# A GRU stage with a PSUM bank for each gate, reset's products first and the update gate's input products late

**Profiler page.** The page is one execution under the profiler, slowest core; times in us unless marked ns, Lnnn a source line. Parts: engine busy times, 40 slices in busy tenths (PEclk is TensorE's granted clock), DMA queues, the critical chain, the costliest instruction groups (busy, mean ns, idle before and its releaser), DMA issues.

```text
span 413.2 us, 14035 instructions
## 1 busy us (share of the span) xinstructions
PE 377.3 (91%) x5664; PEld 271.9 (66%) x5664; DVE 324.8 (79%) x691; ACT 204.2 (49%) x378; POOL 231.0 (56%) x184
## 2 busy tenths in 40 slices
PE   8777788889996999999999999999997978999995
PEld 3655567765654566666665665666666676888884
DVE  2444444446799999999999999999999876978886
ACT  1346666647776166165273471661656334344332
POOL 9335666665899659859859679499693000000000
PEclk9999999999999999999999999999999889999999
DMA  7940000002010100301201102001000000000000
GB/s 235 442 186 0 0 2 1 0 2 103 2 53 2 52 0 0 102 0 32 69 0 60 41 0 76 25 0 51 2 2 0 2 2 3 1 27 8 18 25 25
DMA packets 5974, 17.06 MB, mean 41 GB/s; under 512 B 960, under 2 KB 2368, under 8 KB 5568
## 3 DMA queue, kind: packets, MB, share of 16 engines
q1 hardware_dynamic: 5808, 16.49, 11.5%
q10 hardware_dynamic: 144, 0.26, 0.2%
HBM read 15.70 MB, written 1.05 MB: 41 GB/s over the span
## 4 chain that ended last, share of the span: by engine, by line
PE 69%; DVE 18%; ACT 5%; issue 3%; DMA 2%; POOL 0%; SPq 0%; DVEq 0%; POOLq 0%
PE ps_qk L352 9%; PE ps_qk L353 9%; PE ps_qk L354 9%; PE ps_o L477 7%; PE ps_s L461 6%; PE ps_o L375 5%; PE ps_o L352 5%; PE ps_o L353 5%; PE ps_o L354 5%; PE ps_s L352 3%; PE ps_s L353 3%; PE ps_s L354 3%; DVE p_bd L903 2%; DMA w_gru<-w_hh_dram 2%; DVE stateT L851 2%
## 5 line engine op out<-in xcount | busy, mean ns | idle before, releaser
L1143 POOL TENSOR_TENSOR arena<-arena 128x1024 f32<-128x1024 f32 x32 | 75.3, 2364 | 42.1 <-DVE arena L870 42.0
L677 ACT COPY k_bd<-arena 32x1024 f32<-32x1024 f32 x64 | 66.8, 1044 | 7.1 <-POOL arena L1143 6.3
L352 PE MATMUL ps_qk<-hs_hi,w_lo 128*128 128x512 f16 (+2 forms) x184 | 53.2, 316 | 0.9 <-POOL hs_lo L1121 0.9
L353 PE MATMUL ps_qk<-hs_lo,w_hi 128*128 128x512 f16 (+2 forms) x184 | 53.0, 314 | 0.0
L354 PE MATMUL ps_qk<-hs_hi,w_hi 128*128 128x512 f16 (+2 forms) x184 | 53.0, 314 | 0.0
L903 DVE STREAM_TRANSPOSE p_bd<-soft 32x512 f32<-32x512 f32 x64 | 44.9, 702 | 1.0
L866 DVE TENSOR_TENSOR arena<-ps_qk,tab 128x1024 f32<-128x1024 f32 x30 | 36.6, 1218 | 6.9 <-PE ps_qk L354 6.9
L477 PE MATMUL ps_o<-p_bd,v_s 128*64 128x128 f32 x512 | 33.1, 285 | 5.0 <-DVE o_lo L914 4.2
L375 PE MATMUL ps_o<-w_gru,stateT 128*32 128x128 f32 x512 | 20.6, 278 | 17.8 <-DVE stateT L851 17.2
L832 DVE SCALAR_TENSOR_TENSOR cand<-reset,ps_o 128x64 f32<-128x64 f32 x32 | 7.1, 220 | 37.8 <-ACT reset L636 37.8
L694 ACT COPY v_s<-ps_o 128x512 f32<-128x512 f32 x32 | 18.8, 586 | 36.4 <-PE ps_o L354 36.4
(11 more groups left out here) (138 smaller groups left out, 979.1 us busy)
## 6 DMA issues: line engine op xcount, KB each, us to landing
raw_qk<-w_qk_dram SPq DMA_DIRECT2D x6, 512.0 KB, 3.3
arena<-w_first_dram SPq DMA_DIRECT2D x1, 2520.0 KB, 16.1
arena<-w_first_dram SPq DMA_DIRECT2D x1, 2100.0 KB, 20.5
raw_v<-w_v_dram SPq DMA_DIRECT2D x7, 256.0 KB, 2.5
raw_o<-w_o_dram SPq DMA_DIRECT2D x7, 256.0 KB, 2.6
w_gru<-w_conv_dram SPq DMA_DIRECT2D x1, 1024.0 KB, 4.8
out_dram<-arena SPq DMA_DIRECT2D x4, 256.0 KB, 2.2
w_gru<-w_ih_dram SPq DMA_DIRECT2D x1, 768.0 KB, 6.8
```

Source lines behind the costliest of these rows:

```text
L352: pe.matmul(ps, a_lo, b_hi, start=first, stop=False)
L353: pe.matmul(ps, a_hi, b_lo, start=False, stop=False)
L677: last = nc.scalar.copy(k_bd[rows, :, half * BH:(half + 1) * BH, h, :], k_s[rows, :, half * BH:(half + 1) * BH, :])
L1143: nc.gpsimd.tensor_tensor(into, both[:, 0], both[:, 1], ALU.add).then_inc(qk_rotated, 1)
```

**Old kernel.**

| what | value |
|---|---|
| time, median of 3 | 414.36 us (413.93 to 415.25) |
| profiled execution: time, span | 414.99 us, 413.2 us |
| TensorE, weight loads, VectorE busy | 91%, 66%, 79% |
| ScalarE, GpSimd busy | 49%, 56% |
| L395, 24 warming products | 1.20 to 9.05 us |
| state products waiting for the turned state, 13 to 95 us | 17.2 us in 30 waits, at most 0.8 us |
| `w_ih`, `w_hh` from issue to landing | 6.8 us, 8.0 us |
| last state products of the GRU after | 92.56 us |

**Computes.**

```python
def cell(h, x):
    gi = x @ W_ih + b_ih
    gh = h @ W_hh + b_hh
    i_r, i_z, i_n = jnp.split(gi, 3, axis=-1)
    h_r, h_z, h_n = jnp.split(gh, 3, axis=-1)
    r = jax.nn.sigmoid(i_r + h_r)
    z = jax.nn.sigmoid(i_z + h_z)
    n = jnp.tanh(i_n + r * h_n)
    h_new = (1.0 - z) * n + z * h
    return (h_new, h_new)
...
x = x + _L0_attn_ref(_L0_cond_ref(cond_2048, x, L0_cond_W_ih, ...), L0_attn_Wq, ...)
x = x + _L0_ffn_ref(_L0_cond2_ref(x, cond_2048[:, None, :], L0_cond2_b), ...)
```

**Patch.** Each of r and z has one PSUM bank for all steps, n has one for each parity. The state's products come in the order r, n, z in three groups of 64 columns with a semaphore each; before, r and n were one group of 128 columns. The biases and input products of r and n stand ahead, then the chunk of projections if any, then a wait for the previous step's `fresh`, then z's bias and input products, then the state's products. The candidate stays in SBUF. VectorE's wait for `kept_ready` ahead of `state` is gone; a wait for `cand_gates` is new. The initial state and a shorter first part of x (4 steps, not 8) go to ScalarE's queue; SyncE's queue begins with the two weights and waits for them before the large loads. Warming products are 18, not 24. The loop starts at step 0, four last steps are unrolled, and the chunk of steps 24 to 27 is projected one step later. The bias tile has one plane and is split by two ScalarE operations and one of VectorE, in place of three of VectorE.

```diff
-X_FIRST = 2 * A_SPLIT + 2
-WARM = 24
+X_FIRST = 4
+WARM = 18
...
+        gate_r, gate_z, update = ps_s[:, 0, 0:CW], ps_s[:, 1, 0:CW], ps_s[:, 1, CW:2 * CW]
+        bias_n = bias16[:, :].rearrange("p (a n c) -> p a n c", a=2, n=2)[:, :, 0, :]
+        def gate_n(u):
+            return ps_o[:, u, 0:2 * CW].rearrange("p (a c) -> p a c", a=2)
...
-            sp.dma_start(state[:, :], h0).then_inc(h0_loaded, 16)
-            sp.dma_start(xT[:, :, 0:X_FIRST, :], x_t[:, :, 0:X_FIRST, :]).then_inc(x_first_loaded, 16)
             sp.dma_start(wih, w_ih).then_inc(wih_loaded, 16)
             sp.dma_start(whh, w_hh).then_inc(whh_loaded, 16)
+            sp.wait_ge(whh_loaded, 16)
...
-            def gru_step(t, u, first=False):
-                pe.matmul(ps_o[:, u, 0:3 * CW], ones16[:, :], bias16[:, 0:3 * CW], start=True, stop=False, skip_group_check=True)
-                pe.matmul(ps_s[:, u, 0:CW], ones16[:, :], bias16[:, 3 * CW:4 * CW], start=True, stop=False, skip_group_check=True)
+            def add_input(bank, cols, w_cols, u):
+                for k in range(KC):
+                    for c in range(CB):
+                        mm = pe.matmul(bank[BATCH * c:BATCH * (c + 1), cols], x_now[:, u, k, :], wih[:, k, c, w_cols],
+                                       start=False, stop=False, skip_group_check=True)
+                return mm
+            def add_state(bank, cols, w_cols, u):
+                for k in range(KC):
+                    for c in range(CB):
+                        mm = pe.matmul(bank[BATCH * c:BATCH * (c + 1), cols], stateT[:, 1 - u, k, :], whh[:, k, c, w_cols],
+                                       start=False, stop=(k == KC - 1), skip_group_check=True)
+                return mm
+            def gru_inputs(t, u):
+                pe.wait_ge(reset_ready, t + 1)
+                pe.matmul(gate_r, ones16[:, :], bias16[:, CW:2 * CW], start=True, stop=False, skip_group_check=True)
+                pe.matmul(gate_n(u), ones16[:, :], bias_n, start=True, stop=False, skip_group_check=True)
                 pe.wait_ge(x_ready, t + 1)
-                for bank, cols, w_cols in ((ps_o, slice(0, 2 * CW), slice(0, 2 * CW)), (ps_s, slice(0, CW), slice(2 * CW, 3 * CW))):
-                    for k in range(KC):
-                        for c in range(CB):
-                            mm = pe.matmul(bank[BATCH * c:BATCH * (c + 1), u, cols], x_now[:, u, k, :], wih[:, k, c, w_cols],
-                                           start=False, stop=False, skip_group_check=True)
-                mm.then_inc(x_projected, 1)
-                if first:
-                    pe.wait_ge(whh_loaded, 16)
+                add_input(ps_s[:, 0, :], slice(0, CW), slice(CW, 2 * CW), u)
+                add_input(ps_o[:, u, :], slice(0, CW), slice(0, CW), u)
+            def gru_state(t, u):
+                pe.wait_ge(fresh_ready, t + 1)
+                pe.matmul(gate_z, ones16[:, :], bias16[:, 3 * CW:4 * CW], start=True, stop=False, skip_group_check=True)
+                add_input(ps_s[:, 1, :], slice(0, CW), slice(2 * CW, 3 * CW), u).then_inc(x_projected, 1)
+                pe.wait_ge(whh_loaded, 16)
                 pe.wait_ge(state_ready, t + 1)
-                for bank, cols, w_cols, ready in ((ps_o, slice(CW, 3 * CW), slice(0, 2 * CW), reset_gates),
-                                                  (ps_s, slice(0, CW), slice(2 * CW, 3 * CW), update_gates)):
-                    for k in range(KC):
-                        for c in range(CB):
-                            mm = pe.matmul(bank[BATCH * c:BATCH * (c + 1), u, cols], stateT[:, 1 - u, k, :],
-                                           whh[:, k, c, w_cols], start=False, stop=(k == KC - 1), skip_group_check=True)
-                    mm.then_inc(ready, 1)
+                add_state(ps_s[:, 0, :], slice(0, CW), slice(0, CW), u).then_inc(reset_gates, 1)
+                add_state(ps_o[:, u, :], slice(CW, 2 * CW), slice(CW, 2 * CW), u).then_inc(cand_gates, 1)
+                add_state(ps_s[:, 1, :], slice(0, CW), slice(2 * CW, 3 * CW), u).then_inc(update_gates, 1)
...
-            pe.wait_ge(bias_ready, 4)
+            pe.wait_ge(ones_ready, CB)
+            pe.wait_ge(bias_ready, 1)
             pe.wait_ge(wih_loaded, 16)
-            gru_step(0, 0, first=True)
-            gru_step(1, 1)
-            with pe.Fori(1, A_HALF) as i:
+            with pe.Fori(0, A_HALF) as i:
                 for u in range(2):
-                    gru_step(i * 2 + u, u)
+                    gru_inputs(i * 2 + u, u)
+                    gru_state(i * 2 + u, u)
             pe.wait_ge(w_split, -(-QK_COLS // SPLIT_STEP))
-            with pe.Fori(0, A_HALF - 1) as i:
+            with pe.Fori(0, A_HALF - 2) as i:
                 for u in range(2):
-                    gru_step(i * 2 + (STEPS // 2 + u), u)
+                    gru_inputs(i * 2 + (STEPS // 2 + u), u)
                     project_chunk(i, u)
-            for u in range(2):
-                gru_step(STEPS - 2 + u, u)
+                    gru_state(i * 2 + (STEPS // 2 + u), u)
+            for t in range(STEPS - 4, STEPS):
+                gru_inputs(t, t % 2)
+                if STEPS - 3 <= t <= STEPS - 2:
+                    project_chunk(A_HALF - 2, t - (STEPS - 3))
+                gru_state(t, t % 2)
+            pe.wait_ge(reset_ready, STEPS + 1)
...
-            act.dma_start(bias_raw[:, :, :], gate_bias).then_inc(bias_loaded, 16)
+            act.dma_start(bias_raw[:, :], gate_bias).then_inc(bias_loaded, 16)
+            act.dma_start(state[:, :], h0).then_inc(h0_loaded, 16)
+            act.dma_start(xT[:, :, 0:X_FIRST, :], x_t[:, :, 0:X_FIRST, :]).then_inc(x_first_loaded, 16)
             nc.scalar.preload_act_table(ACT.Exp)
+            act.wait_ge(bias_loaded, 16)
+            nc.scalar.activation(bias16[:, :], bias_raw[:, 0:4 * CW], ACT.Copy, scale=STATE_SCALE).then_inc(bias_headed, 1)
...
-                    nc.scalar.activation(reset[:, :], ps_o[:, u, CW:2 * CW], ACT.Tanh, scale=0.5 / STATE_SCALE).then_inc(reset_ready, 1)
+                    nc.scalar.activation(reset[:, :], gate_r, ACT.Tanh, scale=0.5 / STATE_SCALE).then_inc(reset_ready, 1)
                     act.wait_ge(update_gates, t + 1)
-                    nc.scalar.activation(ps_s[:, u, CW:2 * CW], ps_s[:, u, 0:CW], ACT.Tanh, scale=0.5 / STATE_SCALE).then_inc(update_ready, 1)
+                    nc.scalar.activation(update, gate_z, ACT.Tanh, scale=0.5 / STATE_SCALE).then_inc(update_ready, 1)
                     act.wait_ge(cand_summed, t + 1)
-                    nc.scalar.activation(cand[:, 1, :], ps_o[:, u, 3 * CW:4 * CW], ACT.Tanh, scale=1.0 / STATE_SCALE).then_inc(cand_ready, 1)
-                    act.wait_ge(hs_saved, t + 2)
+                    nc.scalar.activation(cand[:, 1, :], cand[:, 0, :], ACT.Tanh, scale=1.0 / STATE_SCALE).then_inc(cand_ready, 1)
                     act.wait_ge(x_projected, t + 1)
+                    act.wait_ge(hs_saved, 2)
...
-                    dve.wait_ge(reset_ready, t + 1)
-                    nc.vector.scalar_tensor_tensor(cand[:, 0, :], reset[:, :], 1.0, ps_o[:, u, 2 * CW:3 * CW], ALU.add, ALU.mult)\
+                    dve.wait_ge(cand_gates, t + 1)
+                    dve.wait_ge(reset_ready, t + 2)
+                    nc.vector.scalar_tensor_tensor(cand[:, 0, :], reset[:, :], 1.0, ps_o[:, u, CW:2 * CW], ALU.add, ALU.mult)\
                         .then_inc(reset_done, 1)
                     dve.wait_ge(reset_done, t + 1)
-                    nc.vector.scalar_tensor_tensor(ps_o[:, u, 3 * CW:4 * CW], cand[:, 0, :], 0.5, ps_o[:, u, 0:CW],
-                                                   ALU.mult, ALU.add).then_inc(cand_summed, 1)
+                    nc.vector.scalar_tensor_tensor(cand[:, 0, :], cand[:, 0, :], 0.5, ps_o[:, u, 0:CW], ALU.mult, ALU.add)\
+                        .then_inc(cand_summed, 1)
                     dve.wait_ge(update_ready, t + 1)
-                    nc.vector.scalar_tensor_tensor(ps_s[:, u, 2 * CW:3 * CW], ps_s[:, u, CW:2 * CW], 1.0, state[:, :], ALU.add, ALU.mult)\
+                    nc.vector.scalar_tensor_tensor(ps_o[:, u, 2 * CW:3 * CW], update, 1.0, state[:, :], ALU.add, ALU.mult)\
                         .then_inc(kept_ready, 1)
+                    dve.wait_ge(hs_saved, t + 1)
                     dve.wait_ge(cand_ready, t + 1)
-                    nc.vector.scalar_tensor_tensor(fresh[:, :], ps_s[:, u, CW:2 * CW], 1.0, cand[:, 1, :], ALU.subtract, ALU.mult)\
+                    nc.vector.scalar_tensor_tensor(fresh[:, :], update, 1.0, cand[:, 1, :], ALU.subtract, ALU.mult)\
                         .then_inc(fresh_ready, 1)
-                    dve.wait_ge(kept_ready, t + 1)
-                    dve.wait_ge(fresh_ready, t + 1)
-                    nc.vector.scalar_tensor_tensor(state[:, :], ps_s[:, u, 2 * CW:3 * CW], 0.5, fresh[:, :], ALU.mult, ALU.add)\
+                    dve.wait_ge(fresh_ready, t + 2)
```

(41 more changed lines are left out.)

**Predicted.** The prediction took the GRU's chain from state to state, not an engine's throughput, as the bound in the first 95 us. Gains of 2.6, 0.7, 1.6 and 0.5 us sum to 5.4 us: 409.0 us, range 405.5 to 412.5.

**Outcome.** The kernel now needs 0.71% less time.

The kernel takes 411.3 us (410.81 to 412.7, 4 runs) where it took 414.34 us. The ratio is 0.9929, with a 95% interval of 0.9900 to 0.9958. The spans of the two profiled executions are 413.2 and 410.8 us. Part of the 3.0 us seems to go with the clock and not with the change: at a mean granted TensorE clock of 0.995 or 0.996 three executions of the kernel after took 410.81 to 411.35 us and eight of the kernel before, timed beside the experiments, 412.25 to 414.2 us; at 0.987 to 0.992 one took 412.7 us and sixteen 413.58 to 415.98 us.

A forecast was written before the change was run, and what follows sets the result against it.

The forecast's parts named there:

- VectorE's first operation starts 0.10 to 0.15 us earlier: In each GRU step: it starts 0.82 to 0.87 us after the state, not 0.97 us, waiting also for n's products.
- Without the second wait ahead of the new state 0.07 us goes: Between fresh and state in each step: of 0.33 us, an estimated 0.07 us goes with the second wait.
- A step without projections wins 0.15 us: The 17 GRU steps without projections: 0.15 us won in each, 2.6 us in all.
- z's late products eat some of the gain: z's bias and input products, over 0.5 us, start after fresh, just fit the 0.89 us until state, and cost some gain.
- A step with projections wins 0.05 us: The 14 steps with projections: TensorE has 0.39 us to spare, late z follows a full queue; 0.05 us each, 0.7 us.
- The start wins 1.6 us: Kernel start: six warming products fewer end about 1.3 us earlier, weights land near 9 us; 1.6 us won.
- A late chunk and an unrolled start give 0.5 us: GRU loop: projecting a chunk late and unrolling the start were together to win about 0.5 us.
- The strong way to the other side, z setting the pace at 416.5 us: z behind fresh and chunk: steps with projections grow 0.27 us, others win nothing; 416.5 us; slower by over 0.3%: 0.06.

**Why the prediction was right in direction and too large in size.**

The time was forecast at 409.0 us with a range of 405.5 to 412.5 us; it is 411.3 us, ratio 0.9929 (0.9900 to 0.9958). The forecast gain was 5.4 us, the measured one 3.0 us, of which about 1.6 us are left when executions at like granted clock are compared (an estimate, from few of them). So that the total stayed in the range is in part luck.

The main cause of the gain is that reset's state products come first, in a group of 64 columns, so that the chain of each step starts earlier. With n's products put ahead of reset's and all else left, the kernel took 417.48 us, the step 2.745 us in place of 2.575 us, and VectorE's first operation began 1.00 us and not 0.83 us after the state products. The main reason why no more came of it is the waits: an operation on the path that has two costs 0.06 to 0.07 us more than with one, even where one of the two was met long before. The change took one such pair off the path and put new ones on it.

Point by point:

- *VectorE's first operation starts 0.10 to 0.15 us earlier*: right, 0.97 us became 0.83 us. It was to wait for n's products and not for reset's alone; in the trace both end within 0.03 us of each other, n's products at 20.49 us and reset's tanh at 20.52 us. This operation too has two waits now; what its second one costs was not taken apart.
- *Without the second wait ahead of the new state 0.07 us goes*: right. Fresh to state went from 0.33 to 0.26 us. The kernel before with that one line taken out took 412.11 us (0.9959, 0.9937 to 0.9982), with a step of 2.56 us: two thirds of what the whole change wins.
- *A step without projections wins 0.15 us*: this step of the prediction failed; it won 0.055 us, so that the 17 steps gave 0.9 us and not 2.6 us. The sum counted the second wait that went and not those that came: VectorE's for `hs_saved` (GpSimd has split the state) beside the one for the candidate's tanh, and TensorE's for `w_hh` in every step. From the candidate's tanh to fresh 0.25 us became 0.36 us, from the transpose to the state products 0.30 us became 0.36 us. With these two waits moved off the path the intervals were 0.29 and 0.30 us, the step 2.43 us and the kernel 409.38 us. A small rest, 0.02 to 0.03 us a step, is the candidate's tanh reading SBUF: 0.26 us, and 0.22 us from PSUM.
- *z's late products eat some of the gain*: not in the steps without projections. With z's products early, TensorE idled 0.43 us and the state products still began 0.36 us after the transpose. The late place would bind only once the chain is faster: with the two waits moved, z's products end just as the state products can begin, at a step of 2.43 us.
- *A step with projections wins 0.05 us*: right in size, 0.055 us, and in part by luck. The reason given was a full queue of TensorE. That is seen in six of the steps, where z's products follow the projections and the state products follow z's without a gap; with the two waits moved, four of them still took 2.54 to 2.57 us. In the others the same two waits set the pace as without projections: with them moved these steps took 2.43 us.
- *The start wins 1.6 us*: mis-sized. The first state products came 1.05 us earlier in the two traces, and how much of that is the change's is open: the kernel before with one wait less, with the old start, began them at 9.56 us, against 9.48 us in the kernel after and 10.53 us in the kernel before. The warming products ended 2.2 us earlier, not 1.3 us, and the weights had landed by 7.8 us, not near 9 us. But the initial state and the first inputs, put behind the bias on the other queue, landed 6.8 and 6.5 us after their issue where they had taken 2.6 and 3.3 us, and TensorE's matrix products waited 0.44 us for the scaled inputs.
- *A late chunk and an unrolled start give 0.5 us*: wrong. In the kernel after the loop begins at step 0, and it is the last four steps that are unrolled. The pauses in the steps that this was to remove, 0.22 and 0.28 us, went, but steps around the loop's ends became longer by 0.17, 0.08, 0.08 and 0.19 us. The first of the two pauses goes with the loads and warming products of the start and not with the loop: with the old start put back into the kernel after, a pause came again, and was longer.
- *The strong way to the other side, z setting the pace at 416.5 us*: it did not come.

The terms as read from the two traces, 1.05 us at the start and 32 x 0.055 = 1.8 us in the steps, make the 2.8 us by which the last projection of the GRU's states begins earlier (96.31 and 93.50 us).

One thing was worth more than the prediction saw. With the start of the kernel before put back into the kernel after, it took 416.81 us: not only 0.7 us of later state products, but a pause of 3.16 us in TensorE that the profile puts down to no wait, while the DMA engines were busy for 0.99 of the time, and a next step that was 1.05 us longer at a lower granted clock. In the kernel before the pause of the same kind was 0.45 us, in the kernel after and its four variants with the new start there was none. So the change of the start also keeps the new loop from a loss that it would have had. What TensorE lacked in that pause is open.

**What to carry to other kernels.**

In a chain of small operations, count the waits of every operation on it: keep the late one alone there, and hang the others on an operation beside the chain, or ahead of the loop if they are met once. Put first the products that the longest chain needs, in a group of their own with a semaphore of their own. When an operand is moved between PSUM and SBUF, look whether an operation of VectorE gets two inputs in SBUF while GpSimd works.

**What the hardware showed that was not expected.**

- A second wait costs 0.06 to 0.07 us on VectorE and on TensorE. In the chain of waits it stands as an entry of the queue (0.02 to 0.04 us) with 0.03 to 0.04 us of issue at each side, where one wait shows 0.02 us in all; ahead of TensorE's state products it shows 0.14 us of issue in place of 0.04 us. The Trainium skill, page "VectorE: DVE Perf Modes", section "Rules for kernel authors", advises to keep down the number of operations, "not sems". With one wait per operation the chain shows 0.02 us ahead of it; for the second one, which cost more in these runs, the measurement decides.
- An operation of VectorE on 128x64 values took 1.69 us in place of 0.23 us while GpSimd ran its subtraction of two SBUF tiles, once both its inputs lay in SBUF; in another kernel 0.98 us in place of 0.23 us. With one input in PSUM it kept its 0.23 us beside the same subtraction. The Trainium skill, page "SBUF — State Buffer", section "SBUF: two separate sides", says that an operation of VectorE with two SBUF inputs and one of GpSimd exclude each other on a shared pair of ports for the whole instruction; the trace agrees, the 1.69 us end within 0.08 us of the subtraction (38.31 and 38.23 us).
- TensorE stood still for 3.16 us without a wait in the profile while the DMA engines were busy for 0.99 of the time, and its mean granted clock was 0.67 in the 5.2 us behind that: sixteen products of 64 columns then took up to 0.66 us in place of 0.43 us.
